# Constant products on TensorE between the last routing steps of a fused attention and mixture-of-experts block

## The chip, the core and the metric

The kernel runs on one core of a Trainium2 chip. The metric is the device time of one execution in microseconds (us), as the median of several runs. TensorE (PE) multiplies, VectorE (DVE), ScalarE (ACT) and GpSimd (POOL) work on the results, and SyncE (SP) issues most transfers.
## What is computed

The reference is one block with gated residuals: attention across the 16 heads of each token (not across tokens), then a layer of eight experts of which each token uses two.

```python
x = x + tanh(g_xattn[0]) * xattn(layernorm(x), ctx, ctx, Wq, bq, Wk, bk, Wv, bv, Wo, bo)
x = x + tanh(g_ffn[0]) * ffn(layernorm(x), router_w, w_gate, w_up, w_down)

def ffn(x, ...):                       # x: [2048, 256], 8 experts of width 512
    logits = x @ router_w.T
    routing_weights, selected = sparsemixer_eval(logits, 0.01)   # top 2, masked softmax gates
    for e in range(8):
        h = silu(x @ w_gate[e].T) * (x @ w_up[e].T)
        out = out + dense_w[:, e:e + 1] * (h @ w_down[e].T)
```

x is 8 batches of 256 tokens of 256 values, in float32.

## The kernel before

The first part is a loop over the 8 batches. In body b each engine works on the attention of batch b and, between its steps, on the projections of batch b + 1 and the routing of batch b - 1. In the last body there is no next batch to project. Routing of a batch has these steps: DVE adds the residual (`residual`, L1090) and normalises (`norm_2`, L1020 to L1026, `normed_2`, L1109); `route_a` on PE turns the tokens (four transposes, L664) and ACT copies them out (L873); `route_b` on PE makes the logits (L678); DVE finds the two largest and who is a member of which expert (`largest`, `choices`, L1152 to L1178) and then the gates (`gates_of`, L1184 to L1191); `route_c` on PE ranks the members (L690, L691); `places` on DVE turns ranks into row addresses (L1197 to L1207) and signals `place_done`. POOL then scatters the tokens to the rows of their experts in memory (L1456).

After the last batch PE counts the members of all batches (`p_count`, L770). From the counts DVE makes the starts of the regions (L1312 to L1314); SP and ACT write blank rows behind each region (L421); DVE makes the table of tiles (L1325 to L1344). When the table, the scattered rows and the blank rows are there, SP loads the rows of the first tile (L547).

The second part is a loop over 39 tiles of 128 rows. In it PE turns the rows (`turn_rows`, L779), multiplies by the gate and up weights (`gates_of` and `ups` of PE, both L787, six products each), turns the hidden values (L808) and multiplies by the down weights (L816); ACT and DVE copy out, apply SiLU and weight the result; POOL adds it to the output (L1503).

The order of every engine's work is written out by hand in the code, and engines wait for each other through named semaphores. The products of the experts read float32 values split in a high and a low part (type fp32r); routing and attention scores use plain float32, of which the trace records each product as two weight loads and two matmuls (one `p_count` shows as x2), while a transpose and an fp32r product show as one. The PSUM bank `pj[0]` holds the last projection of the batches and later the first tile's gate product; `ident` is the identity matrix in the tile of constants `cst`.

The code of the step order at the end of the batches is this.

Of the kernel before, what the change touches and what calls it, by code (L numbers as in the profile page):

```python
# [28 lines left out]
P = 128  # L29
B, S, D = 8, 256, 256  # L30
# [90 lines left out]
def flamingo_block(nc, x, x_perm, ctx_t, gates, wq, wk, wv, bqk, bv, wo, bo, router, wgu, wd, const, out_rows):  # L121
# [4 lines left out]
    with ExitStack() as stack:  # L126
        def sb(name, shape, dt=F32):
            return stack.enter_context(nc.sbuf_tensor(name, shape, dt))

        def bank(name):  # L130
            return stack.enter_context(nc.psum_tensor(name, [P, 512], F32))

        def sem(name):
            return stack.enter_context(nc.semaphore(name))

        cst = sb("cst", [P, C_ALL])
# [97 lines left out]
        def carve(tensor, at, n, shape):  # L235
# [8 lines left out]
        pj = [bank("pj0"), bank("pj1")]  # L244
# [6 lines left out]
        ident = cst[:, C_ID:C_ID + P]  # L251
# [28 lines left out]
        res_step, x1_done, ve2_done, rs2_done, xn2_done, xn2_copied = (sem(n) for n in (  # L280
            "res_step", "x1_done", "ve2_done", "rs2_done", "xn2_done", "xn2_copied"))
# [20 lines left out]
        def batches(eng, body):  # L302

            body(0, 2)
            body(1, 2)
            with eng.Fori(2, B - 2) as b:
                body(b, 2)
            body(B - 2, 1)  # L310
            body(B - 1, 0)
# [19 lines left out]
        def is_last(b):  # L331
            return isinstance(b, int) and b == B - 1

        def rows_of(b):

            return last_rows if is_last(b) else rows
# [4 lines left out]
        def passes(chunks):  # L341

            return [(c, i, j) for c in range(chunks) for i, j in ((HI, HI), (HI, LO), (LO, HI))]
# [33 lines left out]
        def free_for(body, name):  # L377
            bank_no, before = use(body, name)
            at_least(nc.tensor, work_free[bank_no], before)
            return pj[bank_no]  # L380

        def work_bank(body, name):
            return pj[use(body, name)[0]]
# [13 lines left out]
        def turned_bank(b):  # L397
            return ps[1] if is_last(b) else work_bank(b + 1, "turned")

        def logits_bank(b):  # L400
            return (po[1] if is_last(b) else work_bank(b + 1, "logits"))[:, 0:TT * E]

        def rank_bank(b):
            at_end = isinstance(b, int) and b >= B - 2
            return ((ps[0], po[2])[b - B + 2] if at_end else work_bank(b + 1, "rank"))[:, 0:TT * E]
# [161 lines left out]
        def _(pe):  # L567
# [86 lines left out]
            def route_a(b):  # L654

                pe.wait_ge(xn2_done, b + 1)
                if is_last(b):
                    pe.wait_ge(sm_done, STEPS * B)
                    made = turned_bank(b)
                else:  # L660
                    made = free_for(b + 1, "turned")
                for t in range(TT):
                    for c in range(KC):
                        mm = nc.tensor.transpose(made[:, c * S + t * P:c * S + (t + 1) * P],  # L664
                                                 rows_of(b)[:, 0, t, c * P:(c + 1) * P], ident)
                mm.then_inc(x2_turned, 1)

            def route_b(b):
                pe.wait_ge(x2_done, b + 1)
                if isinstance(b, int) and b == 0:  # L670
                    pe.wait_ge(small_in, 48)
                if is_last(b):
                    pe.wait_ge(ot_done, STEPS * B)
                else:
                    free_for(b + 1, "logits")
                for t in range(TT):
                    for c in range(KC):
                        mm = nc.tensor.matmul(logits_bank(b)[:, t * E:(t + 1) * E], xn2_t[:, c, t * P:(t + 1) * P],  # L678
                                              w_r[:, c, :], start=(c == 0), stop=(c == KC - 1))
                mm.then_inc(lg_done, 1)  # L680

            def route_c(b):

                pe.wait_ge(member_done, b + 1)
                if isinstance(b, int) and b >= B - 2:
                    pe.wait_ge(sm_done, STEPS * B)
                    pe.wait_ge(ot_done, STEPS * B)
                else:
                    free_for(b + 1, "rank")
                nc.tensor.matmul(rank_bank(b), earlier, member[:, :, :], start=True, stop=False)  # L690
                nc.tensor.matmul(rank_bank(b), ones, members[:, :, :], start=False, stop=True).then_inc(rank_done, 1)  # L691
# [13 lines left out]
            def project_last(n):  # L705

                pe.wait_ge(ot_done, STEPS * (B - 1) + n + 1)
                for t in range(TT):
                    made = free_for(B - 1, f"last{t}") if n == 0 else work_bank(B - 1, f"last{t}")
                    for q in (2 * n, 2 * n + 1):  # L710
                        for k, (_, op, wp) in enumerate(passes(1)):
                            mm = nc.tensor.matmul(made[:, 0:D], o_t[:, op, q, t * P:(t + 1) * P], w_o[:, wp, q, :],  # L712
                                                  start=(q == 0 and k == 0), stop=(q == QUADS - 1 and k == 2))
                    if n == STEPS - 1:
                        mm.then_inc(proj_done, 1)
# [43 lines left out]
            turn_tokens(0)  # L759
            project(0, OPENING)  # L760
            batches(pe, body)
            project_last(STEPS - 2)
            project_last(STEPS - 1)
            route_c(B - 2)
            route_a(B - 1)
            route_b(B - 1)
            route_c(B - 1)

            pe.wait_ge(place_done, B)
            nc.tensor.matmul(p_count, ones, members[:, 0, :], start=True, stop=True).then_inc(cnt_done, 1)  # L770

            pe.wait_ge(tab_done, 1)
# [793 lines left out]
```

## Time and profile before

| what | us |
|---|---|
| median of 3 runs | 565.81 (565.30 to 566.25) |
| profiled execution, its own time | 561.46 |
| its span, first to last instruction | 559.6 |
| TensorE busy | 487.8, 87% of the span |
| VectorE busy | 392.1, 70% |
| mean granted TensorE clock | 0.945 |

The profiled execution was faster than the three timed ones by about four microseconds, so the span and the table's median are to be compared through differences. A busy share is an average over stages: in the stage that the change touches, between the last batch and the first tile, TensorE is mostly idle.

### The profile page before, as it was taken

How to read it: one execution, taken by the hardware profiler on the slowest of the kernel's cores; microseconds unless marked ns; L12 is line 12 of the kernel's file. 1: busy time of each engine (PE TensorE's matmuls, PEld its weight loads, DVE VectorE, ACT ScalarE, POOL GpSimd, SP SyncE). 2: the span in 40 equal slices, each digit the busy share in tenths (PEclk: the TensorE clock that was granted, in tenths of full speed). 3: DMA queues.
4: the chain of work that ended last, by engine and by line, in shares of the span. 5: the costliest groups of instructions: out<-in, count | busy, mean ns of one | idle time of the engine just before them, and what ended most of it. 6: DMA issues, size and time to landing. Idle time of an engine off the chain costs nothing.

```text
span 559.6 us, 18996 instructions
## 1 busy us (share of the span) xinstructions
PE 487.8 (87%) x6772; PEld 426.8 (76%) x6773; DVE 392.1 (70%) x1341; ACT 265.9 (48%) x816; POOL 174.6 (31%) x145
## 2 busy tenths in 40 slices
PE   2979999899999999999985840899999999999991
PEld 1858888788888888888974740788888888888881
DVE  6766668877687686876875578686666676666661
ACT  3755374362562743626545171544554445544440
POOL 3543122252341421524305142023333233322332
PEclk9999999899999999999997565899999999999997
DMA  8656566533524526244349584033323333233321
GB/s 289 204 180 198 153 183 196 173 97 96 167 84 144 180 59 192 94 112 146 86 139 390 214 335 133 20 58 59 58 48 46 56 56 55 48 47 56 56 33 23
DMA packets 38495, 69.47 MB, mean 124 GB/s; under 512 B 4656, under 2 KB 22832, under 8 KB 36912
## 3 DMA queue, kind: packets, MB, share of 16 engines
q1 hardware_dynamic: 31168, 58.95, 33.3%
q0 software_dynamic: 7152, 9.34, 9.9%
q8 instruction: 31, 0.51, 0.4%
q10 hardware_dynamic: 128, 0.53, 0.4%
q14 instruction: 16, 0.13, 0.1%
HBM read 38.62 MB, written 22.86 MB: 110 GB/s over the span
## 4 chain that ended last, share of the span: by engine, by line
PE 59%; issue 19%; DVE 8%; POOL 6%; DMA 4%; ACT 1%; SPq 1%; POOLq 0%; DVEq 0%; ACTq 0%
PE pj L787 19%; PE po L816 9%; PE pj L594 8%; PE pj L585 5%; PE ps L808 4%; PE pj L701 3%; PE po L641 3%; PE ps L622 2%; POOL expert_rows L1456 2%; DMA expert_rows<-toks,place 2%; PE ps L779 2%; POOL soft L1442 2%; PE pj L712 1%; DVE q_n L1056 1%; DVE soft L1067 1%
## 5 line engine op out<-in xcount | busy, mean ns | idle before, releaser
L787 PE MATMUL pj<-gu,xg_t 128*128 x468 | 127.3, 410 | 1.1 <-DVE xg_t L1380 1.1
L866 ACT ACTIVATE soft<-soft,s_min 128x64 f32<-128x64 f32 x256 | 85.1, 334 | 50.3 <-DVE s_min L1067 50.2
L1503 POOL DMA_INDIRECT out<-y,w_out x39 | 60.9, 1561 | 151.1 <-DVE y L1367 138.4
L787 PEld LDWEIGHTS pj<-gu,xg_t 128*128 128x128 f32 x468 | 83.2, 191 | 15.2 <-issue 1.5
L1442 POOL TENSOR_TENSOR soft<-soft,s_inv 128x512 f32<-128x512 f32 x32 | 33.8, 1056 | 112.3 <-DVE s_inv L1074 112.2
L991 ACT ACTIVATE hid_t<-ps 128x512 fp32r<-128x512 f32 x39 | 23.4, 599 | 94.2 <-PE ps L808 94.2
L1375 DVE TENSOR_TENSOR w_down<-w_d,w_down 128x1024 fp32r<-128x1024 f32 x39 | 47.8, 1225 | 27.8 <-ACT w_down L977 27.8
L816 PEld LDWEIGHTS po<-w_down,hid_t 128*128 128x128 f32 x468 | 61.2, 191 | 4.7 <-DVE hid_t L1385 1.6
L816 PE MATMUL po<-w_down,hid_t 128*128 128x256 f32 x468 | 62.2, 283 | 1.4 <-DVE hid_t L1385 1.4
L1067 DVE CUSTOM_DVE_ANT_0 soft<-ps,cst 128x64 f32<-128x64 f32 x256 | 39.8, 220 | 33.3 <-PE ps L622 33.1
L594 PE MATMUL pj<-xln_t,w_qkv 128*128 128x256 f32 x384 | 51.0, 290 | 4.5 <-DVEq L394 3.0
L594 PEld LDWEIGHTS pj<-xln_t,w_qkv 128*128 128x128 f32 x384 | 47.8, 195 | 7.2 <-DVEq L394 4.5
L585 PE MATMUL pj<-w_qkv,cx_t 128*128 128x512 f32 x192 | 50.1, 410 | 0.8 <-ACT k_n L858 0.8
L594 PE MATMUL pj<-cx_t,w_qkv 128*128 128x256 f32 x384 | 49.2, 284 | 0.7 <-DVE q_n L1056 0.3
L866 ACT ACTIVATION_READ_ACCUMULATOR soft<-soft,s_min 128x1 f32 x256 | 48.0, 187 | 0.0
L594 PEld LDWEIGHTS pj<-cx_t,w_qkv 128*128 128x128 f32 x384 | 46.0, 188 | 2.4 <-DVE q_n L1056 1.9
L701 PE MATMUL pj<-w_o,o_t 128*128 128x256 f32 x336 | 45.2, 292 | 1.3 <-DVE toks L1090 1.3
L701 PEld LDWEIGHTS pj<-w_o,o_t 128*128 128x128 f32 x336 | 42.3, 197 | 3.9 <-issue 2.3
L622 PE MATMUL ps<-k_n,q_n 64*32 64x64 f32 x2048 | 37.7, 283 | 8.7 <-DVE s_min L1067 5.8
L977 ACT ACTIVATE w_down<-w_d 128x1024 fp32r x39 | 41.4, 1060 | 6.8 <-issue 5.8
L585 PEld LDWEIGHTS pj<-w_qkv,cx_t 128*128 128x128 f32 x192 | 35.3, 191 | 10.7 <-issue 2.9
L1385 DVE TENSOR_TENSOR hid_t<-ps,hid_t 128x512 fp32r<-128x512 f32 x39 | 26.9, 691 | 21.4 <-ACT hid_t L991 21.4
(144 smaller groups left out, 762.1 us busy)
## 6 DMA issues: line engine op xcount, KB each, us to landing
k_n<-k_n SPq DMA_DIRECT2D x64, 128.0 KB
values_by_token<-by_turns SPq DMA_DIRECT2D x16, 512.0 KB, 2.6
gu<-in_wgu SPq DMA_DIRECT2D x8, 1024.0 KB, 9.0
xg<-expert_rows SPq DMA_DIRECT2D x39, 129.0 KB, 2.0
w_d<-in_wd SPq DMA_DIRECT2D x8, 512.0 KB, 7.6
toks<-in_x_perm SPq DMA_DIRECT2D x8, 256.0 KB, 5.8
cx<-in_ctx_t SPq DMA_DIRECT2D x8, 256.0 KB, 4.2
toks<-in_x SPq DMA_DIRECT2D x8, 256.0 KB, 3.1
```

Source lines behind the costliest of these rows:

```text
L585: mm = nc.tensor.matmul(made[:, :], cx_t[:, part, c, t * P:(t + 1) * P], w_qkv[:, wp, 2, c, half * HD // 2:(half + 1) * HD // 2], start=(k ...
L594: mm = nc.tensor.matmul(made[:, h * S:(h + 1) * S], w_qkv[:, wp, which, c, ch * P:(ch + 1) * P], src[:, part, c, :], start=(k == 0), stop= ...
L622: mm = nc.tensor.matmul(ps[a][j * HALF_B:(j + 1) * HALF_B, g * BLOCK:(g + 1) * BLOCK], q_n[half, m:m + 4, :].rearrange("p t c -> p (t c)") ...
L701: mm = nc.tensor.matmul(made[:, 0:D], o_t[:, op, n, t * P:(t + 1) * P], w_o[:, wp, n, :], start=(k == 0), stop=(k == 3 * QUADS - 1))
L787: mm = nc.tensor.matmul(out[:, :], xg_t[:, slot, xpart, c * P:(c + 1) * P], gu[:, bass.ds(col + (wpart * WGU + at + c * F), F)], start=(k ...
L816: mm = nc.tensor.matmul(p_y[:, 0:D], hid_t[:, slot, hpart, c * P:(c + 1) * P], w_down[:, slot, wpart, c * D:(c + 1) * D], start=(k == 0), ...
L866: ins = nc.scalar.activation(soft[:, n, k, :], soft[:, n, k, :], ACT.Exp, bias=s_min[:, n, k:k + 1], scale=-1.0, accum_out=s_sum[:, n, k:k ...
L977: nc.scalar.activation(w_down[:, slot, HI, :], w_d[:, bass.ds(col, WD)], ACT.Copy).then_inc(down_hi, 1)
L1067: ins = nc.vector.tensor_tensor_reduce(soft[:, n, k, :], ps[a][:, g * BLOCK:(g + 1) * BLOCK], mask, 1.0, FLT_MAX, ALU.add, ALU.min, s_min[ ...
L1375: nc.vector.tensor_tensor(w_down[:, slot, LO, :], w_d[:, bass.ds(col, WD)], w_down[:, slot, HI, :].bitcast(F32), ALU.subtract).then_inc(do ...
L1442: nc.gpsimd.tensor_tensor(soft[:, n, :, :], soft[:, n, :, :], s_inv[:, n, :].unsqueeze(2).broadcast_to([P, 8, BLOCK]), ALU.mult)\
L1503: pool.indirect_dma_start(out_rows, bass.IndirectOffsetOnAxis(ap=w_out[:, out, 1:2].bitcast(I32), axis=0), y[:, out % 2, :], None, compute ...
```

## The change

A helper `keep_busy(times, columns)` issues that many products of the identity with the first columns of the tile of constants, written into `pj[0]` from the start each time; nothing reads them. It is called five times between the steps at the end, after a wait that the second residual has been read from the bank.

```diff
             batches(pe, body)
+            def keep_busy(times, columns):
+                for _ in range(times):
+                    nc.tensor.matmul(pj[0][:, 0:columns], ident, cst[:, 0:columns], start=True, stop=True)
...
             route_c(B - 2)
+            pe.wait_ge(x1_done, B)
+            keep_busy(12, P)
             route_a(B - 1)
+            keep_busy(4, P)
             route_b(B - 1)
+            keep_busy(11, P)
             route_c(B - 1)
+            keep_busy(6, P)
 
             pe.wait_ge(place_done, B)
             nc.tensor.matmul(p_count, ones, members[:, 0, :], start=True, stop=True).then_inc(cnt_done, 1)
+            keep_busy(15, 3 * P)
```

No other engine's code changes. On PE the routing of the last batch reads as follows, with the added rows marked; `last_rows` are the tokens of the last batch, `w_r` the router's weights, `member` and `members` the choices.

```order
 L691 MATMUL ps<-members,cst 128x16
+L765 MATMUL pj<-cst 128x128 x12
 L664 MATMUL ps<-cst,last_rows 128x128 x4
+L765 MATMUL pj<-cst 128x128 x4
 L678 MATMUL po<-w_r,toks 128x8 x4
+L765 MATMUL pj<-cst 128x128 x11
 L690 MATMUL po<-member,cst 128x16
 L691 MATMUL po<-members,cst 128x16
```

Nothing is moved: each step keeps its place, with 12, 4 and 11 products ahead of it or behind. The same engine a little later, from the count to the first tile's transposes (lines below the helper have numbers higher by 11 in the changed kernel, so L790 there is L779 before):

```order
-L770 MATMUL po<-members,cst 128x8
-L783 TENSOR_LOAD gu_tab
-L783 ISA x2
-L779 MATMUL ps<-cst,xg 128x128 x2
...
+L765 MATMUL pj<-cst 128x128 x6
+L780 MATMUL po<-members,cst 128x8
+L765 MATMUL pj<-cst 128x384 x15
+L794 TENSOR_LOAD gu_tab
+L794 ISA x2
+L790 MATMUL ps<-cst,xg 128x128 x2
```

Six products of 128 columns come to stand ahead of the count, and fifteen of 384 columns between the count and the wait for the table.

## Rows read from the trace of the kernel before

**Rows 1.** The page: TensorE's granted clock in 40 slices, in tenths.

```profile
PEclk9999999899999999999997565899999999999997
```

**Rows 2.** Windows: stretch, its length, busy time (instructions) of each engine, PEclk, DMA.

```profile
320.00:320.50 0.50, 0.50 (x6) 0.50 (x6) 0.50 (x1) 0.00 (x0) 0.00 (x0) 0.96 1.86 229
324.50:326.00 1.50, 0.00 (x0) 0.00 (x0) 1.16 (x6) 1.50 (x2) 0.00 (x0) 1.00 1.01 415
326.50:327.00 0.50, 0.00 (x0) 0.00 (x0) 0.43 (x4) 0.50 (x1) 0.42 (x1) 0.87 0.97 401
327.00:327.70 0.70, 0.00 (x0) 0.00 (x0) 0.70 (x4) 0.13 (x1) 0.00 (x0) 0.50 0.98 398
```

**Rows 3.** The chain that ended last: start us, us, what.

```profile
324.15 0.49 DVE toks L1090
331.50 0.19 DVE lg L1152
335.72 0.18 DVE last_place L1207
336.58 0.17 DVE cnt L1312
342.48 3.43 DMA expert_rows<-blank_rows
346.70 2.08 DMA xg<-expert_rows
350.59 2.92 PE pj L787 x6
355.53 0.70 DVE hid L1359
```

**Rows 4.** Timeline of TensorE: start us, us, line, [idle before <-releaser].

```profile
271.67 0.63 PE L664 MATMUL pj<-cst,toks 128*128 128x128 f32 x4
276.11 0.95 PE L678 MATMUL pj<-w_r,toks 128*128 128x8 f32 x8
286.40 0.29 PE L690 MATMUL pj<-member,cst 128*128 128x16 f32 x2
327.79 1.11 PE L664 MATMUL ps<-cst,last_rows 128*128 128x128 f32 x4 [3.32 <-DVE last_rows L1109]
329.58 1.87 PE L678 MATMUL po<-w_r,toks 128*128 128x8 f32 x8 [0.69 <-ACT toks L873]
333.77 0.61 PE L690 MATMUL po<-member,cst 128*128 128x16 f32 x2 [2.31 <-DVE members L1178]
348.83 0.69 PE L779 MATMUL ps<-cst,xg 128*128 128x128 f32 x2 [12.29 <-DMA xg<-expert_rows]
```

**Rows 5.** Chain in the tile loop: prices of fp32r products, and one period.

```profile
359.92 1.43 PE po L816 x12
361.35 0.45 PE ps L808 x4
361.80 1.39 PE pj L787 x6
366.21 0.50 PE ps L808 x4
```

**Rows 6.** Timeline of VectorE and ScalarE around the last routing and the first tile.

```profile
327.65 2.35 DVE L1120 TENSOR_TENSOR gu<-gu 128x1024 fp32r<-128x1024 f32 x2
333.54 0.17 DVE L1178 TENSOR_TENSOR members<-members,member 128x8 f32<-128x8 f32 x1
334.71 0.23 DVE L1191 TENSOR_SCALAR last_rows<-gate,g_tanh 128x4 f32<-128x4 f32 x1
351.43 1.28 ACT L986 ACT_TABLE_LOAD   x1
353.55 0.60 ACT L986 ACTIVATE sil<-pj 128x512 f32<-128x512 f32 x1 [0.84 <-PE pj L787]
354.45 0.42 DVE L1380 TENSOR_TENSOR xg_t<-ps,xg_t 128x256 fp32r<-128x256 f32 x1 [1.58 <-ACT xg_t L981]
```

## The prediction

> **What bounds the kernel now.** I read the slices of the page first. TensorE's granted clock is near the upper level nearly everywhere and lower in one place, slices 22 to 26 of 40, which is about 294 to 364 us [rows 1]. There the last batch ends, the last routing runs and the first expert rows are fetched. Windows over this place show how the clock moves: it is at the upper level from about 320 us [rows 2], while PE works through the last projections without a break; PE falls idle at about 324.5 and the clock is still 1.00 until 326, 0.87 in the half microsecond behind 326.5, and 0.50 from 327.0 on. It is still low when the first tile's six gate products run from 350.59 on: they take 2.92 us [rows 3], where later tiles need 1.39 for six [rows 5].
>
> The chain of waits says what this costs. From the residual at 324.15 to the first tile the end is set by a string of short steps in which PE, ACT and DVE hand over to each other; PE's part is small, but all of it falls in the low clock. Behind the count the chain goes through the writing of the blank rows (landed at 345.91) and the load of the first rows (346.70, 2.08 us) [rows 3]. From the second tile on PE itself is the chain, one tile in 4.86 us (361.35 to 366.21 [rows 5]). So a microsecond won before the first tile should come out at the end as a microsecond.
>
> **The terms, in the order of the program.** A plain float32 product shows as two recorded passes, so the five calls are 24, 8, 22, 12 and 30 passes.
>
> *Price of a pass of 128 columns.* No row shows one. Below: eight logit passes of 8 columns take 0.95 us at the upper clock, 0.119 each [rows 4]; that is a weight load with next to no streaming. Above, in case each recorded pass streams its columns twice: a 256-column fp32r pass is 1.43/12 = 0.119 us [rows 5]. The two meet, so I take 0.119. If load and stream did not overlap, a pass could cost up to their sum, 0.238; both rows already hold a load and a stream side by side, so I keep this as the unlikely upper end.
>
> *First call, 24 passes.* They start when the residual is done, 324.7, and take 2.86 us, to 327.55. Before, PE waited 3.32 us and began the transposes at 327.79 [rows 4]. The cover is the normalisation on DVE; 0.2 us of it is left, so the cost is nothing, and at 0.13 us a pass it would begin to cost. What it gives: the clock has no idle stretch to fall in, and the four transposes should take the 0.63 us of batch 6 (271.67), not 1.11: **-0.48**.
>
> *Second call, 8 passes.* 0.95 us, where PE waited only 0.69 us for ACT's copy [rows 4]. It is longer than its cover: **+0.26** on the path. The logits behind it take 0.95 instead of 1.87: **-0.92**. Together the logits reach DVE 1.14 us earlier, at 330.36 instead of 331.50 [rows 3]. DVE must be free by then: its two subtractions of expert weights end at 330.00 [rows 6]. It is, by 0.36 us.
>
> The rule that speaks against this call is in the Trainium skill, "TensorE: Matmul & The Clock Gate", Part 3 (what overlaps and what doesn't): matmuls start and end strictly in program order, only weight loads are pulled ahead. By it every microsecond by which a call outlasts its cover is paid by the step behind it. The trace agrees in that every row of PE here starts in the order of the code; the terms above and below are those of an engine in order.
>
> *Third call, 22 passes.* 2.62 us, cover 2.31 [rows 4], so the ranking starts 0.3 us after the members are known, at about 332.9, and its two products (0.29 each at the upper clock, 0.61 before) end near 333.5. DVE doesn't ask for them then: it makes the gates until 334.94 [rows 6], in the new time 333.80. So neither the 0.3 us nor the faster ranking counts: **0**. The gates hide it by 0.3 us.
>
> *Fourth call, 12 passes.* 1.43 us from 333.5, to 334.95. The addresses were ready at 335.90 [rows 3], now at 334.76, so the count starts 0.2 us late: **+0.2**. The count is a product like each of the two ranking ones, 0.29 instead of 0.61 [rows 4]: **-0.3**. The counts reach DVE at 336.58 - 1.14 - 0.1 = 335.34.
>
> Sum at the count: -0.48 + 0.26 - 0.92 + 0.2 - 0.3 = **-1.24**. POOL's scatter hangs on the addresses (-1.14), the blank rows on the count (-1.24); the blank rows land last, so the first rows should arrive at 347.55 instead of 348.78.
>
> *Fifth call, 30 passes of 384 columns.* No row shows a plain product this wide. Below: between the fp32r passes of 256 (0.119) and 512 columns (1.39/6 = 0.232) [rows 5] a stream of 384 columns is 0.175, in all 5.3 us. Above: each recorded pass streams twice, 0.35, in all 10.5 us. At the lower clock twice that, 21 us. The cover is the wait for the rows, 12.29 us [rows 4], which shifts as a whole. Up to 0.41 us a pass it costs nothing, and both ends at the upper clock stay below; I take 0.35, so PE is busy to about 346 and then idle for 1.7 us or so until the rows come. The Trainium skill, "FP8 and Floating Point Precision", TensorE Precision Notes, gives true float32 as four passes through the array. With two recorded passes that would be two streams in each, an estimate of 10.5 us for this call; counted as recorded it would be 5.3. No run here shows which.
>
> *First tile.* If the clock is still at the upper level when its gate products start, they take 1.39 us, not 2.92 [rows 3, 5], and the two transposes ahead of them, by the ratio 0.63 to 1.11 of the other transposes, 0.39, not 0.69 [rows 4]. Not all of this counts. ACT's table load ends at 352.71 [rows 6]; the SiLU behind it, the copy of the next rows and DVE's low part, 353.55 to 354.87 or 1.3 us [rows 6], hold DVE's multiplication until about 354.1 instead of 355.53 [rows 3], with a little for hand-overs 354.2. That is 1.3 us, and 0.3 from the transposes: at most -1.6. But after the call PE is idle for about 1.7 us, then makes two transposes, then idles again about 1.1 us through ACT and DVE before the gates. An idle stretch of the first kind with little before and after it dropped the clock in this trace (idle from 324.5, lower by 327.0). So I take **0** here as the likelier: the clock falls between the call and the gate products, and the tile is as slow as before.
>
> Against the profiled execution's own 561.46 us (559.6 of it the span) the sum gives 560.2. The timed runs had a median of 565.81, about four more than the profiled one; that offset I leave as it is, so the forecast is 565.81 - 1.24 = **564.6 us**.
>
> **Rivals.**
>
> *The first tile is fast as well.* For it: 30 passes of 0.38 or more would end so close to the rows that the idle stretch is under a microsecond. Against it: the sum of pauses before the gates. Then -1.24 - 1.6: 563.0 us.
>
> *The calls eat what they give.* If a pass of 128 columns costs 0.15 rather than 0.119, the first call ends 0.5 us late, the second costs 0.51 instead of 0.26, the third is late by about 0.7 in place of 0.3, which passes the gates, and the fourth adds 0.4 more: about 1.5 us, which cancels the 1.24. Time 565.8, no change.
>
> *Slower: the last call outruns the rows.* Its point is 0.41 us a pass. If 384 plain columns cost 0.69 (the doubled stream at the lower clock, should identity products not hold the clock up), 30 passes are 20.7 us, and the first transposes wait 8.4 us for them in order. With the gain ahead of it kept that is 565.81 + 8.4 - 1.24 = 573 us. For it: no row prices this width. Against it: the rows at the upper clock end at 0.35. That the products don't hold the clock at all, which would be the change not doing what it does, ends here too, since every call is then twice as long as priced and longer than its cover.
>
> **How the numbers follow.** Chances: the forecast 0.50, the fast first tile 0.22, eaten 0.17, the last call late 0.07, some other loss 0.04. About 0.2%, 1.1 us, is what a measurement of this kernel can tell from no change, and the forecast of -1.24 lies just beyond it: of its 0.50 I count 0.30 as faster and 0.20 as within. The fast tile is faster but for 0.01. Faster 0.30 + 0.21 = 0.51 and a little, 0.52; within 0.20 + 0.16 = 0.36; slower 0.12. The range goes from the fast tile with some luck, 562.6, to the eaten gain with a little loss, 566.0. The forecast's own range is 564.0 to 565.2.
>
> **What would show it.** The granted clock should be 1.00 from 320 us through the count and the last call. The four transposes should take 0.63 us and start at about the same time as before, the logits 0.95, the step to DVE's copy of the logits should come at 330.4, the addresses at 334.8, the first rows at 347.5. The fifth call's length tells the price of a wide plain pass, and the gate products of the first tile (2.9 or 1.4 us) whether the clock held. The prediction is wrong if the passes of 128 columns come at more than 0.13 us each, if the blank rows land at the same time as before because something else holds them, or if the tile loop gives the gain back, its period growing beyond 4.86 us.

## The result and the profile after

The changed kernel took 560.50 us (median of 7, 559.48 to 562.65), the kernel before 564.07 over the 7 executions that were timed in all. The ratio is 0.9941 with a 95% interval of 0.9915 to 0.9966: 3.3 us less, between 1.9 and 4.8. The forecast was 1.24 us less and 564.6 us, with a range from 562.6 to 566.0; the direction held, the size and the range did not.

TensorE's timeline after the change, over the stretch of [rows 4] (start us, us, line, idle before and what ended it):

```profile
323.58 2.95 PE L765 MATMUL pj<-cst 128*128 128x128 f32 x24 [0.23 <-DVE toks L1101]
326.69 0.66 PE L664 MATMUL ps<-cst,last_rows 128*128 128x128 f32 x4 [0.16 <-DVE last_rows L1120]
328.08 1.02 PE L678 MATMUL po<-w_r,toks 128*128 128x8 f32 x8
331.49 0.31 PE L690 MATMUL po<-member,cst 128*128 128x16 f32 x2
333.66 0.39 PE L780 MATMUL po<-members,cst 128*128 128x8 f32 x2 [0.20 <-DVE last_place L1218]
333.91 9.92 PE L765 MATMUL pj<-cst 128*128 128x384 f32 x30
346.40 0.44 PE L790 MATMUL ps<-cst,xg 128*128 128x128 f32 x2 [2.57 <-DMA xg<-expert_rows]
347.91 2.27 PE L798 MATMUL pj<-gu,xg_t 128*128 x6 [1.07 <-DVE xg_t L1391]
```

The 3.32 us wait ahead of the transposes is now 0.16, the 2.31 ahead of the ranking and the 0.69 ahead of the logits are filled. The transposes, the logits and the ranking run at the upper clock's times. The last call ends 2.57 us before the first rows come.

The chain that ended last, for the pieces of [rows 3]:

```profile
323.05 0.49 DVE toks L1101
329.13 0.19 DVE lg L1163
333.37 0.25 DVE last_place L1218
334.09 0.17 DVE cnt L1323
339.98 3.54 DMA expert_rows<-blank_rows
344.33 2.03 DMA xg<-expert_rows
347.91 2.27 PE pj L798 x6
352.77 0.70 DVE hid L1370
```

The last residual starts at 323.05, 1.10 us earlier than in the trace of before; that part of the program is unchanged, so from here on the two are compared from the residual. The logits come 6.08 us behind it instead of 7.35, the counts 11.04 instead of 12.43, the first row transposes 23.36 instead of 24.68, the first multiplication of DVE 29.72 instead of 31.38. The first two rows of the windows below show the clock still up through the pause, the last two how it drops, at about 348.7, after the gate products have begun at 347.91 (stretch, its length, busy time of the engines, granted clock, DMA):

```profile
344.00:346.40 2.40, 0.00 (x0) 0.00 (x0) 1.75 (x2) 0.00 (x0) 0.00 (x0) 1.00 0.20 55
346.40:348.00 1.60, 0.53 (x3) 0.29 (x3) 0.50 (x2) 0.71 (x2) 0.00 (x0) 1.00 0.29 83
348.00:349.00 1.00, 1.00 (x4) 0.89 (x5) 0.04 (x1) 0.98 (x2) 0.00 (x0) 0.85 0.00 0
349.00:351.50 2.50, 2.50 (x8) 1.93 (x8) 1.56 (x2) 1.91 (x3) 0.00 (x0) 0.50 0.18 53
```

So in this trace the change brings 1.66 us up to the first multiplication, 1.39 of them in the routing. The timed difference is about twice that. The question for the runs was where the other half comes from.

### The profile page after: what moved, and what is told of

The parts are those of the page before. It is cut to its first block, busy times and chain, and to the rows that moved or that the text cites. A ratio compares the mean times of both kernels' runs of the same rounds, so it can differ in the third digit from the quotient of the medians.

```text
span 557.6 us, 19188 instructions
## 1 busy us (share of the span) xinstructions
PE 500.6 (90%) x6868; PEld 435.7 (78%) x6869; DVE 392.7 (70%) x1341; ACT 266.2 (48%) x816; POOL 174.5 (31%) x145
## 4 chain that ended last, share of the span: by engine, by line
PE 59%; issue 18%; DVE 9%; POOL 6%; DMA 4%; ACT 1%; SPq 1%; POOLq 0%; DVEq 0%; ACTq 0%
PE pj L798 19%; PE po L827 9%; PE pj L594 9%; PE pj L585 5%; PE ps L819 4%; PE pj L701 3%; PE ps L622 3%; PE po L641 3%; POOL expert_rows L1467 2%; DMA expert_rows<-toks,place 2%; POOL soft L1453 2%; PE ps L790 2%; DVE q_n L1067 1%; PE pj L712 1%; DVE toks L1120 1%
## 5 line engine op out<-in xcount | busy, mean ns | idle before, releaser
L798 PEld LDWEIGHTS pj<-gu,xg_t 128*128 128x128 f32 x468 | 83.2, 191 | 14.9 <-issue 1.3
L701 PE MATMUL pj<-w_o,o_t 128*128 128x256 f32 x336 | 43.9, 287 | 1.3 <-DVE toks L1101 1.3
L701 PEld LDWEIGHTS pj<-w_o,o_t 128*128 128x128 f32 x336 | 41.0, 191 | 3.9 <-issue 2.3
```

What stands on the lines that cost most here:

```text
L701: mm = nc.tensor.matmul(made[:, 0:D], o_t[:, op, n, t * P:(t + 1) * P], w_o[:, wp, n, :], start=(k == 0), stop=(k == 3 * QUADS - 1))
L798: mm = nc.tensor.matmul(out[:, :], xg_t[:, slot, xpart, c * P:(c + 1) * P], gu[:, bass.ds(col + (wpart * WGU + at + c * F), F)], start=(k ...
```

## The experiments

Two theories. **A:** the routing gain is fixed, and the rest is the first tile, whose time hangs on where the low clock falls; the trace of before that the forecast was read from happened to be a short one. **B:** it all comes from the four short calls (or from somewhere outside this stretch), and the last call does nothing.

All runs in one table. Times are us behind the start of the last residual, each from the kernel's own trace: the count reaching DVE, the first row transposes, the first multiplication; then the six gate products of the first tile, the mean tile period from the second multiplication to the last, and the timed ratio to the kernel before with its interval.

| kernel | count | transposes | multiplication | gate products | tile period | ratio |
|---|---|---|---|---|---|---|
| before | 12.43 | 24.68 | 31.38 | 2.92 | 4.99 | |
| before_again | 12.44 | 26.10 | 33.47 | 2.92 | 4.99 | |
| before_third | 12.06 | 24.29 | 31.99 | 2.92 | 4.99 | |
| before_fourth | 12.05 | 24.43 | 32.13 | 2.92 | 4.99 | |
| after | 11.04 | 23.36 | 29.72 | 2.27 | 5.01 | 0.9941 (0.9915 to 0.9966) |
| after_again | 11.03 | 24.06 | 30.87 | 2.92 | 5.00 | 0.9941 (0.9918 to 0.9964) |
| after_third | 11.06 | 23.16 | 30.40 | 2.92 | 4.99 | |
| routes_only | 11.05 | 23.23 | 30.47 | 2.92 | 4.99 | 0.9952 (0.9926 to 0.9979) |
| last_only | 12.45 | 24.50 | 29.39 | 1.64 | 4.99 | 0.9958 (0.9930 to 0.9987) |
| last_doubled | 11.05 | 30.30 | 35.13 | 1.65 | 5.00 | 1.0047 (1.0023 to 1.0070) |
| hold_tile | 11.06 | 23.42 | 28.31 | 1.69 | 5.06 | 0.9936 (0.9903 to 0.9970) |
| hold_again | 11.03 | 23.16 | 28.05 | 1.64 | 5.06 | |
| early_fill | 11.06 | 23.51 | 29.88 | 1.95 | 4.99 | 0.9970 (0.9948 to 0.9992) |
| all_fill | 11.05 | 23.49 | 28.38 | 1.65 | 4.99 | 0.9921 (0.9894 to 0.9948) |

From the first multiplication to the end of the span every trace takes 204.1 to 204.8 us, but for the two of the hold kernel (208.5 and 208.7). So what is won before the first tile does come out at the end, with that exception.

**The four short calls alone** (routes_only).

```diff
-            keep_busy(15, 3 * P)
```

> The change without its last call (the fifteen wide products behind the count). Theory A, the place: the four short calls bring about 1.3 us by themselves, as in the trace of the changed kernel (residual to count 12.4 us before, 11.0 after), and what is beyond that in the timed 3.3 us comes from the first tile. Then this kernel is 1.0 to 1.6 us faster than the kernel before, its gate products take about 2.9 us, and the count lies 11.0 us behind the residual. Theory B, the short calls do it all: about 3 us faster, and the last call is without effect.

The count lies where the changed kernel has it, and the gate products run at the lower clock:

```profile
347.94 0.69 PE L789 MATMUL ps<-cst,xg 128*128 128x128 f32 x2 [12.21 <-DMA xg<-expert_rows]
349.70 2.92 PE L797 MATMUL pj<-gu,xg_t 128*128 x6 [1.07 <-DVE xg_t L1390]
```

The trace is as A has it. The timed gain, 2.7 us with an interval of 1.2 to 4.2, is larger than A's 1.0 to 1.6, but not clear of it, nor of B's 3. And the multiplication, at 30.47, lies within 0.14 us of the mean of the changed kernel's three traces (30.33), with ratios whose intervals overlap: behind the four short calls, the last call shows next to nothing.

**The last call alone** (last_only).

```diff
-            keep_busy(12, P)
-            keep_busy(4, P)
-            keep_busy(11, P)
-            keep_busy(6, P)
```

> The change's last call alone, without the four short ones. The thirty passes begin at the lower clock. Theory A: the routing takes as long as before, and the last call brings the rest, 1 to 2 us, since the first tile then meets the upper clock for part of its gate products. Theory B: no difference from before (within 0.5 us).

The routing is as slow as before (count at 12.45), yet the multiplication comes at 29.39, earlier than in any trace of the changed kernel. TensorE's timeline shows why:

```profile
338.14 11.90 PE L765 MATMUL pj<-cst 128*128 128x384 f32 x30
350.37 0.44 PE L786 MATMUL ps<-cst,xg 128*128 128x128 f32 x2 [0.33 <-DMA xg<-expert_rows]
351.88 1.64 PE L794 MATMUL pj<-gu,xg_t 128*128 x6 [1.07 <-DVE xg_t L1387]
```

The call begins at the lower clock, takes 11.90 us instead of 9.92, and so ends 0.33 us before the rows. Over that short a pause the clock stays up here, and the gate products take 1.64 us. Windows of the same trace show it coming up:

```profile
341.00:342.00 1.00, 1.00 (x3) 0.52 (x2) 0.93 (x3) 0.00 (x0) 0.91 (x1) 0.50 0.91 273
342.00:343.00 1.00, 1.00 (x4) 0.59 (x3) 0.86 (x8) 0.00 (x0) 0.70 (x2) 0.93 0.37 132
352.00:354.00 2.00, 2.00 (x10) 1.68 (x11) 1.06 (x1) 1.98 (x2) 0.00 (x0) 1.00 0.12 23
```

B, in which the last call does nothing, fails where that call stands alone: it is worth 2.4 us (0.7 to 3.9; A had 1 to 2). Behind the short calls it adds next to nothing, as routes_only showed. The two halves are not additive. In the changed kernel the routing is faster, so the call runs at the upper clock throughout, ends earlier, and a pause opens behind it.

**The last call doubled** (last_doubled).

```diff
-            keep_busy(15, 3 * P)
+            keep_busy(30, 3 * P)
```

> The changed kernel with thirty wide products in the last call in place of fifteen. At the 0.331 us a pass of the changed kernel's trace (9.92 us for 30) they take 19.8 us against a wait of 12.5, so the rows are turned 7.4 us late, strictly in order. The first tile then surely runs at the upper clock, which gives back 1.0 to 1.4: about 6 us slower than the changed kernel, 2.5 to 4 us slower than the one before. If PE could pull the row transposes ahead, or if the products are cut short, it is no slower than the changed kernel.

```profile
335.29 19.60 PE L765 MATMUL pj<-cst 128*128 128x384 f32 x60
354.72 0.38 PE L790 MATMUL ps<-cst,xg 128*128 128x128 f32 x2
356.18 1.65 PE L798 MATMUL pj<-gu,xg_t 128*128 x6 [1.07 <-DVE xg_t L1391]
```

60 passes take 19.60 us, 0.327 each, and the row transposes stand right behind them, 30.30 us after the residual, 6.8 later than the mean of the changed kernel's three traces (23.53). The multiplication is only 4.8 late (35.13 against a mean of 30.33): the upper clock gives 2.0 back, more than the 1.0 to 1.4 expected. The kernel is 2.6 us slower than before, and the trace puts it 4.8 behind the changed one, where about 6 was expected. Matmuls were neither pulled ahead nor dropped. The Trainium skill's rule that matmuls keep program order ("TensorE: Matmul & The Clock Gate", Part 3) agrees with this row.

**The pause closed** (hold_tile, twice).

```diff
-            keep_busy(15, 3 * P)
+            keep_busy(18, 3 * P)
...
             turn_rows(0, 0)
+            keep_busy(4, P)
             gates_of(0, 0, first)
```

> The changed kernel with eighteen wide products in the last call instead of fifteen (36 passes of 0.331, 11.9 us of the 12.5 us wait), and four narrow ones (0.95 us of a wait of 1.07) between the first row transposes and the first gate products. Theory A: the clock is at the upper level through the whole first tile in every execution, its gate products take 1.4 to 1.6 us, and the kernel is 0.8 to 1.5 us faster than the changed one. Rival: the table load of ScalarE or the wait of DVE bounds the first tile anyway, and the time is that of the changed kernel within 0.4 us.

> The kernel with the longer last call and the products ahead of the first gate products, once more. Its first trace had GpSimd's sends at 2.07 us instead of 1.56 and a tile period of 5.06 us. If that belongs to the execution and not to the kernel, this trace shows 1.56 and 4.99, and the multiplication again 28.3 us behind the residual; if it belongs to the kernel, the sends are at 2.07 again.

```profile
335.09 11.86 PE L765 MATMUL pj<-cst 128*128 128x384 f32 x36
347.64 0.44 PE L790 MATMUL ps<-cst,xg 128*128 128x128 f32 x2 [0.69 <-DMA xg<-expert_rows]
347.91 1.06 PE L765 MATMUL pj<-cst 128*128 128x128 f32 x8
349.14 1.69 PE L798 MATMUL pj<-gu,xg_t 128*128 x6 [0.18 <-DVE xg_t L1392]
```

The stage does what A says: the multiplication at 28.31 and 28.05, 2.0 to 2.3 us earlier than the changed kernel's mean, with the clock at 1.00 all along. The rival, that ScalarE's table load bounds the first tile anyway, fails as put (no more than 0.4 us won), but the load is the next bound: in this trace the gate products end at 350.83, the load only at 351.27, and the SiLU starts at 351.28.

But in time the kernel is not clearly faster than the changed one (0.9936 against 0.9941, where 0.8 to 1.5 us was expected). Both traces lose more in the loop and behind it than the first tile won. The tile period is 5.06 instead of 4.99, 2.4 us over 37 tiles, and the span ends 16.6 and 16.7 us behind the last multiplication instead of 14.4 to 14.6: together about 4.4 us. GpSimd's sends of the results are the place. Between 380 and 560 us the chain that ended last lies in their transfers for 83.2% in both traces, for 2.0% in before's, where TensorE is the chain. The row of the sends (busy us, mean ns of one, idle and what ended it) in hold_tile:

```profile
L1515 POOL DMA_INDIRECT out<-y,w_out x39 | 80.8, 2073 | 133.7 <-DMA out<-y,w_out 114.4 <-DVE y L1379 19.3
```

A send takes 2.07 us where every other kernel's trace has 1.56, and sends now wait for the transfer before them, not for VectorE. A send takes 4.3 us from issue to landing (median, 400 to 530 us) where before has 3.7; one behind the other they set the tile period. The code of the loop is the same. The second trace was to tell whether this belongs to the kernel or to the execution, and it shows 2.05. But both traced executions are long ones, 562.90 and 563.34 us: the median of the twelve timed is 559.14, and seven took 559.46 or less, which leaves little room for a loop 4.4 us longer. So the long sends probably come in some executions of this kernel and not in others. What lengthens them is open.

**Calls in the last body, and everything together** (early_fill, all_fill).

```diff
+                if last:
+                    free_for(B - 1, "logits")
+                    keep_busy(5, P, 1)
                 scores(b, 3)
                 ahead("q0", "q1")
                 weigh(b, 0)
+                if last:
+                    keep_busy(18, P, 1)
```

> The changed kernel with two further calls in the last body, into the other projection bank: five narrow products ahead of the last scores (1.2 us of a wait of 2.2) and eighteen behind the first weighing (4.4 us of a wait of 5.3). If the low clock from 300 to 320 us is what PE's share of the chain there costs, the transposes (1.1 to 0.65), the two weighings (1.3 to 0.9 each), the logits (1.9 to 0.95) and the first projection (2.9 to 1.5) shorten, 2.5 to 4.5 us in all, and the residual comes that much earlier. Rival: VectorE's copies bound this stretch, and less than 1 us comes out.

> The calls of the last two kinds together: the added ones in the last body, eighteen wide products behind the count and four narrow ones ahead of the first gate products. If the pieces add up, the first tile's multiplication lies 28.3 us behind the residual as with the longer last call alone, the residual is 2.5 to 4.5 us earlier, and the kernel is 5 to 7 us faster than the one before. If they overlap in one bound, it is no faster than the better of the two alone.

Early_fill is the changed kernel with these calls into bank `pj[1]`; it gains nothing by them. Its ratio, 0.9970 against the change's 0.9941, looks like a loss, but the intervals overlap. Its timeline:

```profile
301.51 0.90 PE L641 MATMUL po<-soft_t,by_turns 32*64 32x64 f32 x63
306.56 0.26 PE L641 MATMUL po<-soft_t,by_turns 32*64 32x64 f32 x1 [4.16 <-issue]
306.75 5.70 PE L720 MATMUL pj<-cst 128*128 128x128 f32 x36
312.28 0.60 PE L664 MATMUL pj<-cst,toks 128*128 128x128 f32 x4
```

63 of 64 weighing products run, the last one comes 4.16 us later with no releaser shown, and only then the call, at the lower clock for the first 3 us of its 5.70. The transposes behind it start at 312.28; in the changed kernel's trace they start at 306.50, at the lower clock. What the upper clock then saves only makes up for that. So the expected 2.5 to 4.5 us failed, and not for the rival's reason (VectorE): the call was to fill a wait, but here it came behind the pause instead of in it. All_fill's trace has the same pause, 3.95 us. What caused it is not shown.

All_fill adds hold_tile's calls; the last-body part again brings nothing (last residual at 324.42 us of the span, 323.05 to 324.32 in the changed kernel), but the first tile is as in hold_tile (28.38) and here the period is 4.99. GpSimd's row in its trace:

```profile
L1521 POOL DMA_INDIRECT out<-y,w_out x39 | 60.9, 1561 | 149.4 <-DVE y L1385 136.6 <-DMA out<-y,w_out 12.8
```

With 558.79 us (median of 7; 560.42 for the changed kernel measured beside it) it is the fastest of all by its median, 4.4 us below the kernel before, where 5 to 7 was expected; the intervals of its ratio and the changed kernel's overlap.

**More traces of the two kernels** (after_again, before_again, before_third, before_fourth, after_third; both unchanged).

> The changed kernel once more, for its trace and more timed executions. If the changed kernel's gain is a fixed piece (routing) and a changing piece (first tile), the count again lies 11.0 us behind the residual to within 0.1, while the gate products take anything from 1.6 to 3.0 us. If the gain of the first trace was an accident of that execution, the count's distance moves as well.

> The kernel before once more, for a second trace. If its first tile depends on where the clock comes back, the multiplication of the first tile lies anywhere from 31.0 to 33.0 us behind the residual (31.4 in the first trace), while the count stays at 12.4. If the stage is the same in every execution, both are the same within 0.1, and the timed difference beyond 1.7 us comes from elsewhere.

> The kernel before, a third trace. If the time from the residual to the first tile's multiplication is set by where the blank rows land and by how long the low clock lasts into the tile, it lies again between 31.0 and 33.6 us (31.4 and 33.5 so far), with the count at 12.4; if the first trace was the usual case, it lies within 0.3 of 31.4.

> The kernel before, a fourth trace, with the same expectation as the third: the count at 12.4 us behind the residual, the multiplication between 31.0 and 33.6.

> The changed kernel, a third trace. Count at 11.0 us behind the residual; the multiplication between 29.5 and 31.0 (29.7 and 30.9 so far). If its mean over three traces lies 2 us or more below that of the kernel before over four, the timed gain comes out of this stage; if it lies 1.5 us or less below, part of it comes from elsewhere.

In before_again the blank rows took 4.83 us to land and the low clock lasted into the second product group of the first tile, so that the multiplication came at 33.47, beyond the expected 31.0 to 33.0:

```profile
339.30 0.17 DVE cnt L1312
345.18 4.83 DMA expert_rows<-blank_rows
352.96 0.70 PE ps L779 x2
354.72 2.92 PE pj L787 x6
358.07 2.23 PE pj L787 x6
360.33 0.70 DVE hid L1359
```

In before_third the clock fell a little later, so that the four transposes still ran at the upper one, and both product groups of the first tile were slow:

```profile
326.12 0.66 PE L664 MATMUL ps<-cst,last_rows 128*128 128x128 f32 x4 [3.33 <-DVE last_rows L1109]
348.52 2.92 PE L787 MATMUL pj<-gu,xg_t 128*128 x6 [1.07 <-DVE xg_t L1380]
351.52 2.91 PE L787 MATMUL pj<-gu,xg_t 128*128 x6
```

The count therefore isn't fixed in the kernel before (12.05 to 12.44; two of the three expectations on it missed), while it is in the changed one (11.03 to 11.06 in nine traces with the short calls). In after_again the pause behind the last call was 3.29 us, because the blank rows were late, and the clock went down before the rows came:

```profile
348.38 0.69 PE L790 MATMUL ps<-cst,xg 128*128 128x128 f32 x2 [3.29 <-DMA xg<-expert_rows]
350.14 2.92 PE L798 MATMUL pj<-gu,xg_t 128*128 x6 [1.07 <-DVE xg_t L1391]
```

Over the traces the multiplication lies 32.24 us behind the residual before (mean of four: 31.38, 33.47, 31.99, 32.13) and 30.33 after (mean of three): 1.9 us. The trace that the forecast was read from is the shortest of the four. That lies just under the 2 us that after_third's expectation asked for. Of the timed 3.3 us this stage shows 1.9, the lower edge of the interval. The traced executions themselves differ by no more: their times average 562.28 us before and 560.41 after, 1.9 apart, while the timed medians are 564.07 and 560.50. So the four traced executions of the kernel before are 1.8 us short of those timed for the result (0.9 of the later 35 and 21, whose medians are 563.13 and 563.16). Where the longer executions spend the remaining 1.4 us, and whether that is a real gain of the change, no trace shows; the last residual alone lies at 322.48 to 326.86 before and at 323.05 to 324.32 after, a spread larger than the remainder.

## Why the prediction missed

**The routing terms held in sum.** Price of a narrow pass: 0.119 forecast; 24 passes took 2.95 us from first start to last end, 0.123. First call: 0.16 us of its cover was left, 0.2 forecast. Logits: 1.27 us earlier against the profiled before, 1.14 forecast. Count: 1.39 against 1.24. Third call: the gates hid it, as forecast. Two costs were too high. The second call was to cost 0.26; from the transposes to the logits it took 1.39 us, against 1.34 in before_third, where the transposes ran at the upper level without a call, so it cost about 0.05. The fourth was to cost 0.2; it ended 0.20 us before the addresses were there and cost nothing, while the count gave 0.2 instead of 0.3. Against the mean of four traces of before the count comes 1.20 earlier.

**The wide pass** was taken at 0.35 us and measured 0.331 (9.92/30). Single streams would have been 0.175. The Trainium skill's four passes for true float32 ("FP8 and Floating Point Precision", TensorE Precision Notes) agree with this: the estimate from them was 10.5 us for the call.

**The step that failed is the size of the gain, in the term of the first tile, set to 0.** The forecast said that the clock falls between the last call and the gate products "and the tile is as slow as before". In two of the three traces it did fall there; in the first it fell at about 348.7, with the gate products already running. The tile was not as slow as before. From row transposes to multiplication it took 6.70 us in the trace that the forecast was read from and 7.37, 7.70, 7.70 in the other three of before, as the low clock lasted into the second group of products; the changed kernel took 6.36, 6.81 and 7.24. The means, 7.37 and 6.80, give 0.57 us, not 0, though the two sets overlap. The rows themselves arrive 1.34 us earlier by the means (24.87 to 23.53), close to the 1.24 of the sum. Together that is the 1.9; the 1.4 us between it and the timed 3.3 are in no trace, so this part of the miss stays open. Nor do the runs show that the last call made the tile faster: routes_only, without it, took 7.24, as long as the slowest of the three.

**The second step that failed is the base.** The forecast took 565.81, the median of three executions, and left its four microseconds above the profiled execution as they were. Over seven the median of the same kernel is 564.07, and 563.13 and 563.16 over 35 and 21 further ones. With 564.07 the same sum gives 562.8. Of the 4.1 us between the forecast 564.6 and the measured 560.5, 1.7 are base and 2.3 size. The price of a tile was a single reading too: 4.86 us for one period, where the mean over the loop is 4.99 in the kernel before.

**The rivals.** The fast first tile (1.6 us at most, once the clock holds) did not happen in the changed kernel but is real: hold_tile shows 2.0 to 2.3 us against the changed kernel's mean. Its condition was put as the length of the pauses, and the runs bear that out: pauses of 0.33 and 0.69 us left the clock up, one of 2.37 did not. The eaten gain did not come: a pass cost 0.123, not 0.15 (at 0.15 the third call, 3.3 us over a wait of 2.31, would have been 1.0 late, not the 0.7 in its sum). The last call outrunning the rows needs 0.41 us a pass and did not come either; last_doubled shows what it would have cost, in order.

## What to carry to other kernels

Work that nobody reads can pay on a stretch of short dependent steps, if it ends before the step behind it: price it by its slower end and compare it with the wait it covers, since TensorE took everything in order here (last_doubled). Let a filler reach close to the start of the work it is meant to speed up: the pause of 2.4 to 3.3 us behind the last call left this kernel little or nothing of what the call gave by itself, and with the pause closed the first tile was 2.0 to 2.3 us faster. And a stretch whose length hangs on when the clock moves has to be read from several executions, the base of a forecast too.

## What the runs showed that was not expected

The clock can drop while TensorE is already busy again: in the changed kernel's trace it was 1.00 through the pause of 2.57 us and dropped at about 348.7, with the gate products running since 347.91. The fast first tile has a floor of its own: with the clock held, its SiLU waits for ScalarE's table load. GpSimd's sends took 2.07 and 2.05 us in both traces of one build and 1.56 in all others, with the same code in the loop. In the last body of early_fill and all_fill TensorE stood 4.16 and 3.95 us ahead of a single product with no releaser shown; the changed kernel's trace has at this place only a wait for VectorE.
